# Relation rows of a graph network's first hop: one fp32 matmul of one-hots a tile in place of two bf16 matmuls

**Profiler page.** How to read it: one execution, slowest core, us unless ns; L and a number is a source line. 1 busy time by engine, 2 the same in 40 slices (tenths; PEclk the granted TensorE clock), 3 DMA queues, 4 the chain that set the end, 5 groups by cost and what they waited for, 6 DMA issues and landing times. The chain is left out here.

```text
span 8678.2 us, 203848 instructions
## 1 busy us (share of the span) xinstructions
PE 7163.8 (83%) x47184; PEld 5419.6 (62%) x47184; DVE 6642.6 (77%) x31661; ACT 6080.8 (70%) x15300; POOL 6242.2 (72%) x6574
## 2 busy tenths in 40 slices
PE   5777777776799999999978888888887888888885
PEld 4555555555577777777756666666665666666664
DVE  7888888887688888888877776667666776767777
ACT  3888888888667666766657676666665766666664
POOL 5777777777677777777757777777766777777774
PEclk7777777777799999999989999999998999999998
DMA  3222222222477777777756666666656666666664
GB/s 88 54 53 54 53 54 54 54 54 53 130 239 242 237 238 236 241 233 236 239 164 189 187 188 186 185 185 187 185 158 174 190 186 184 186 187 187 187 185 124
DMA packets 1175438, 1397.76 MB, mean 161 GB/s; under 512 B 212604, under 2 KB 880029, under 8 KB 1174029
## 3 DMA queue, kind: packets, MB, share of 16 engines
q1 hardware_dynamic: 963382, 949.73, 35.1%
q0 software_dynamic: 210448, 433.19, 20.5%
q10 hardware_dynamic: 480, 2.48, 0.1%
HBM read 874.50 MB, written 182.91 MB: 122 GB/s over the span
## 5 line engine op out<-in xcount | busy, mean ns | idle before, releaser
L741 POOL DMA_INDIRECT tails<-node_rows,tables x4836 | 4570.0, 945 | 1746.4 <-issue 1545.0
L2200 ACT ACTIVATE att<-att,low 128x128 f32<-128x128 f32 x4992 | 1595.3, 390 | 1021.1 <-DVE low L2073 764.2
L2151 PE MATMUL banks<-rt,weight_t 128*128 128x129 f32 x9984 | 1611.8, 290 | 543.1 <-DVE acc L2022 508.8
L703 POOL DMA_INDIRECT l_rows<-in_x_dram,l_idx x1664 | 1598.5, 961 | 507.2 <-issue 481.5
L2065 DVE TENSOR_TENSOR rt<-banks,tails 128x128 f32<-128x128 f32 x4992 | 1108.2, 284 | 1039.5 <-DMA tails<-node_rows,tables 948.5
L2151 PEld LDWEIGHTS banks<-rt,weight_t 128*128 128x128 f32 x9984 | 1280.3, 191 | 874.4 <-issue 462.5
L2022 DVE SCALAR_TENSOR_TENSOR acc<-acc,fade,banks 128x129 f32 x4992 | 1731.6, 347 | 69.6 <-issue 26.2
L2029 DVE CUSTOM_DVE_ANT_0 att<-banks,agg 128x128 f32<-128x128 f32 x4992 | 1418.3, 285 | 407.5 <-PE banks L2121 396.3
L2121 PE MATMUL banks<-right,window 128*128 128x128 f32 x9984 | 1324.6, 276 | 0.0
L2136 PE MATMUL banks<-tables,k_sb 128*128 128x512 f32 x2496 | 1301.4, 603 | 9.4 <-ACT right L2178 9.4
L2121 PEld LDWEIGHTS banks<-right,window 128*128 128x128 f32 x9984 | 1221.1, 193 | 3.5 <-issue 2.5
(11 more groups left out here) (354 smaller groups left out, 9336.1 us busy)
## 6 DMA issues: line engine op xcount, KB each, us to landing
window<-qt SPq DMA_DIRECT2D x4992, 64.0 KB
agg<-pairs_kept SPq DMA_DIRECT2D x832, 384.0 KB
pairs_kept<-agg SPq DMA_DIRECT2D x416, 384.0 KB
rows_in<-tile_rows SPq DMA_DIRECT2D x208, 512.0 KB
tails<-node_rows,tables POOLq DMA_INDIRECT x4836
l_rows<-in_x_dram,l_idx POOLq DMA_INDIRECT x1664
node_rows<-agg SPq DMA_DIRECT2D x4, 1024.0 KB, 6.0
out_dram<-result SPq DMA_DIRECT2D x3, 1024.0 KB
```

Of the source, the lines that this page charges most:

```text
L703: e.indirect_dma_start(out=rows[:, g, t, :], out_offset=None, in_=of, in_offset=bass.IndirectOffsetOnAxis(ap=idx[:, b, first + t:first + t ...
L741: e.indirect_dma_start(out=rows[:, g % TAILS, t, :], out_offset=None, in_=of, in_offset=bass.IndirectOffsetOnAxis(ap=dense_others[:, at:at ...
L2151: mm = s.e.matmul(bank[b_acc + t // 2][:, t % 2 * WIDE:t % 2 * WIDE + WIDE], weight_t[:, s.slot(lag, 2), t, :], rt[:, s.slot(lag, RING), t ...
L2200: last = s.e.activation(weight[:, g2, t, :], att[:, g2, t, :], ACT.Exp, scale=-1.0, bias=low[:, g8, t + 1:t + 2])
```

**Starting point.**

| | us |
|---|---|
| median of 3 executions (8681.46 to 8687.37) | 8681.96 |
| the profiled execution's own time | 8679.95 |
| span of its trace | 8678.2 |
| TensorE matmul busy | 7163.8 (83%) |
| VectorE busy | 6642.6 (77%) |
| GpSimd busy | 6242.2 (72%) |
| ScalarE busy | 6080.8 (70%) |

**Reference program.**

```python
def _L1_gnn_ref(entity_emb, edge_emb, q_w, k_w, edge_index, edge_type, ...):
    head, tail = edge_index[0], edge_index[1]
    rel = edge_emb[edge_type]                      # 206250 x 128, from 64 rows
    agg, out = entity_emb, zeros
    for _ in range(3):                             # hops
        h, t = agg[head], agg[tail]
        left = h @ q_w
        right = tanh(rel * t @ k_w)
        att = sum(left * right, axis=1)
        w = softmax of att over the edges of each head
        msg = w[:, None] * rel * t
        agg = segment_sum(msg, head) / count       # then scaled to length 1
        out = out + agg + entity_emb
    return out
```

**Modification.** The embedding is kept whole in fp32, on 64 partitions, without the split into three parts. VectorE writes the one-hots of 64 types as fp32 on 64 partitions, where it wrote them as bf16 on 128 (each type's row twice), and TensorE makes a tile's relation rows by one fp32 matmul, where there were two bf16 matmuls that added up in PSUM.

```diff
-        emb_hi_mid = tensor(top, "emb_hi_mid", [P, z.D], BF16)
-        emb_lo = tensor(top, "emb_lo", [z.T, z.D], BF16)
+        emb_rows = tensor(top, "emb_rows", [z.T, z.D])
...
                     def relations():
                         e.wait_ge(s_given.h, 64)
-                        e.tensor_copy(hi[:, :], emb[:, :]).then_inc(s_emb.h, 1)
-                        e.wait_ge(s_emb.h, 4)
-                        e.tensor_tensor(left[:, :], emb[:, :], hi[:, :], ALU.subtract).then_inc(s_emb.h, 1)
-                        e.wait_ge(s_emb.h, 5)
-                        e.tensor_copy(mid[:, :], left[:, :]).then_inc(s_emb.h, 1)
-                        e.tensor_copy(emb_hi_mid[0:z.T, :], hi[0:z.T, :])
-                        e.wait_ge(s_emb.h, 6)
-                        e.tensor_copy(emb_hi_mid[z.T:P, :], mid[z.T:P, :])
-                        e.tensor_tensor(emb_lo[:, :], left[0:z.T, :], mid[0:z.T, :], ALU.subtract)
+                        e.tensor_copy(emb_rows[:, :], emb[0:z.T, :])
...
-                hot_type = tables[:, spare_at + 2 * BANK:spare_at + 2 * BANK + GROUP * P].bitcast(BF16).rearrange("p (u t q) -> p u t q", u=2, t=GROUP)
+                hot_type = tables[:, spare_at + 2 * BANK:spare_at + 2 * BANK + 2 * GROUP * P].rearrange("p (u t q) -> p u t q", u=2, t=GROUP)
...
-                        s.e.tensor_scalar(hot_type[:, g2, :, :], rows_in[:, g4, :, 0, :], row_half[:, 0:1], None, ALU.is_equal)\
+                        s.e.tensor_scalar(hot_type[0:z.T, g2, :, :], rows_in[0:z.T, g4, :, 0, :], row[0:z.T, 0:1], None, ALU.is_equal)\
                             .then_inc(s_oht.h, 1)
...
                         for t in range(GROUP):
-                            s.e.matmul(bank[b_rel + g2][:, t * P:t * P + P], hot_type[:, g2, t, :], emb_hi_mid[:, :], start=True, stop=False)
-                            mm = s.e.matmul(bank[b_rel + g2][:, t * P:t * P + P], hot_type[0:z.T, g2, t, :], emb_lo[:, :], start=False, stop=True)
+                            mm = s.e.matmul(bank[b_rel + g2][:, t * P:t * P + P], hot_type[0:z.T, g2, t, :], emb_rows[:, :], start=True, stop=True)
                         mm.then_inc(s_rel.h, 1)
```

More of the change, by code:

```diff
@@ L682, in gnn_two_layers @@
         spare_at = dense_at + z.dense_tiles
-        assert spare_at + 2 * BANK + GROUP * P <= 4 * z.slot_tiles
+        assert spare_at + 2 * BANK + 2 * GROUP * P <= 4 * z.slot_tiles
         assert (z.sections - 1) * WIDE < 1 << PLACE_AT and TAILS * GROUP << PLACE_AT < 1 << 24
@@ L1576, in gnn_two_layers @@
             emb = tensor(tabled, "emb", [P, z.D])
-            hi = tensor(tabled, "hi", [P, z.D], BF16)
-            left = tensor(tabled, "left", [P, z.D])
-            mid = tensor(tabled, "mid", [P, z.D], BF16)
             row_base = tensor(tabled, "row_base", [P, z.sblocks])
```

**Estimate beforehand.** The prediction took GpSimd's tail gather to set the first hop's pace. Of some 18 us from its rate, part stays with DMA traffic; the drain gains 2 or 3: about 11 us less, 8671 us, 8 in 10 between 8648 and 8689.

**Outcome.** The edit hardly moved the run time (+0.23%).

| | before, us | after, us |
|---|---|---|
| median (13 executions each, measured side by side) | 8681.96 | 8699.9 |
| span of the profiled execution | 8678.2 | 8694.1 |

The ratio is 1.0023, with a 95% interval of 1.0015 to 1.0030: the change makes the kernel slower by about 18 us.

What follows compares the result with a forecast made beforehand.

Steps and rivals of the forecast that it cites:

- The gather sets the pace, and TensorE's time hardly reaches the end: First hop: GpSimd's tail gather, 1.283 us a tile, bounds; of TensorE's 158 us saved, little reaches the end.
- the difference between the first and the second hop's gather rate: First hop's gather coming down to 1.271 us a tile would gain 0.012 us times 1612 tiles, some 18 us.
- TensorE gets 0.38 us a group back: Relation rows: four fp32 matmuls at 0.89 us replace eight bf16 at 1.27 us; 158 us over 416 groups.
- that VectorE's idle time absorbs the slower one-hot: First hop: fp32 one-hot adds at most 0.37 us a group, covered by VectorE's 95.8 us idle ahead of products.
- The way named for a slower outcome: Slower one-hot delays products and the gather awaiting freed tails: 0.06 us a group, 25 us, 8707 us; slower 0.11.
- heavier DMA traffic: First hop: said to cause part of the 0.012 us a tile gather gap to the second hop, and to stay.

**Why the prediction was wrong.**

The forecast was 8671 us, with 8648 to 8689 as its range; 8699.9 us were measured, slower than before where a little faster was forecast.

**The main cause.** The fp32 one-hot write collides with the tail gathers. In the first hop the gathers on GpSimd follow each other almost without waiting for another engine, and VectorE's compare of the types, which now writes 64 x 512 fp32, takes 472 ns (median) where the bf16 write took 346. A gather that meets it at the wrong moment takes up to 1199 ns in place of 944. Before the change 51 of the hop's 1612 gathers took over 960 ns, after it 212, each of these beside a one-hot write; together the gathers grew from 1525.5 to 1540.5 us, most of the 18 us by which the kernel became slower. With the fp32 write alone, and the bf16 matmuls kept, the gathers took 1544.7 us and the kernel was 15 us slower. The gathers that begin 200 to 300 ns after a one-hot write began show it best. Before the change there were 110 of them, none over 960 ns; after it 105, all of which took 1008 to 1089 ns, together 8.0 us more than the median would make. The bf16 write is over within 144 ns of such a gather's start, the fp32 write only 191 to 269 ns after it.

- **The gather sets the pace, and TensorE's time hardly reaches the end: this held.** With the fp32 matmuls alone, and the bf16 one-hot write kept, the kernel took 8676.4 us against 8678.05 (ratio 0.9998, 0.9989 to 1.0007). The forecast still credited 11 us to them, most of it out of the difference between the first and the second hop's gather rate (1.283 and 1.271 us a tile). None of it could be measured.
- **"TensorE gets 0.38 us a group back" was sized too high.** The 0.38 us was taken from four fp32 matmuls of the attention step in full flow, 0.89 us. The relation matmuls of a group took 1.09 us after the change against 1.27 us before it, so 0.18 us came back. This had no effect on the time.
- **The step that failed: that VectorE's idle time absorbs the slower one-hot.** The write's length was bounded well enough (at most 744 ns said, 487 measured as a mean), and VectorE's own time is indeed absorbed: a copy out of PSUM of 219 ns added to every group of the first hop left the kernel at 8682.47 us against 8688.08. (With a one-hot of 675 ns, made by another instruction, it no longer was: the gathers then waited 47.6 us for the products.) What was left out, and so put at nothing, is that this write takes something away from GpSimd while it runs: 15.0 us of longer gathers. Idle time on VectorE does not cover that, because the engine that pays is the one without slack.
- **The way named for a slower outcome had the right instruction and about the right time, 8707 us, but the wrong route.** It let the write delay the products, and so the gather that waits for freed tails. Those waits went only from 17.2 to 21.8 us in the hop; the gathers themselves got longer. That its time came near was luck.
- **The sign of it stood in the trace of before.** The gather's mean was 947 ns in the first hop and 944 in the second, where there is no such write, and the one-hot's mean, 372 ns, lay above its median of 346, with single ones up to 577: the two engines hindered each other already. The 3 ns between the two means are a part of the 12 ns by which a tile of the first hop took longer; the forecast put part of the 12 down to heavier DMA traffic and did not see the collision.

The Trainium skill, in "SBUF — State Buffer", section "Who interferes with whom", says that VectorE and GpSimd share a pair of SBUF ports, that tensor_scalar can enter modes that take this pair, and that whichever instruction comes first keeps the other out for the whole of its length. The traces agree in that the tensor_scalar write lengthens gathers and a read of PSUM of 219 ns does not: 212 of the 398 gathers that overlap the one took over 960 ns, 1 of the 398 that overlap the other. They differ in that in 81 of the overlaps, where the write began 200 to 300 ns after the gather, neither of the two took over 4 ns longer than its median; here the measurement decides, and an overlap alone is not enough. That it is these ports, and nothing else that the two share, no run here shows by itself. The same section says that a tensor_tensor with both inputs in SBUF contends with GpSimd's reads, and relates a probe in which it did not stall a DMA. The gather here reads its row numbers from the SBUF tile `tables`, and a one-hot made by tensor_tensor with both inputs in SBUF did lengthen it, one gather to 1469 ns and all together by 19.6 us. That agrees with the rule on reads, and this form is no way out: the kernel took 8773.39 us.

**What to carry to other kernels.**

Where an engine has no slack, ask of every instruction that a change makes longer on another engine what it takes from the first one while it runs, and not only whether its own engine has time for it; compare the mean of the tight engine's instruction with its median, and with a stretch where the suspect does not run. A widened data type is a change to the engine that writes it, too: here one fp32 matmul for two bf16 gained nothing, and the wider one-hot that it needs cost 15 us. Each half of such a change can be run alone, and here that settled what the readings of the pair left open.

**What the runs showed of the hardware that was not expected.**

- Only some overlaps count. By a count over the first hop after the change, 398 gathers overlap a one-hot write and 212 of them are over 960 ns; the rest keep to the 944 ns. In 81 of these overlaps the write began 200 to 300 ns after the gather, and neither took over 4 ns longer than its median. The other way round, one-hot writes that began 400 to 700 ns after a gather took up to 707 ns in place of 472, so the write waits as well.
- The same compare, 512 elements a partition, took 346 ns (median) from bf16 to bf16 on 128 partitions, 472 ns from bf16 to fp32 on 64, and about 675 ns as a tensor_tensor with two inputs in SBUF.
